# Two windowed attentions on eight cores: transposed maxima moved to another bank, sums two periods behind, and a new order of the last periods and tails

## The chip, the cores and the metric

The kernel runs on the eight cores of one Trainium2 chip (trn2). Each core works on its own two images and no core waits for another. The metric is the device time in microseconds of the slowest core. A core has five engines that run their own instruction streams and wait for each other through semaphores: TensorE (PE in the profile, with its weight loads as PEld), VectorE (DVE), ScalarE (ACT), GpSimd (POOL) and SyncE (SP), which here issues the DMAs. TensorE, VectorE and ScalarE reach PSUM; TensorE's clock is granted at one of two levels, 1.2 or 2.4 GHz, and the profile shows the mean of it as a share of the full one.

## What is computed

Two residual blocks, each a group norm and an attention over 14 x 14 tokens with 12 heads of 16 channels. Layer 0 has plain projections with low-rank additions; layer 1 has a depthwise 3 x 3 convolution and a layer norm per head on q, k and v, and adds q to the result. Both have relative position terms.

```
# layer 0, x: (16, 14, 14, 192)
qkv = x @ qkv_w.T + qkv_b;  q, v get x @ la.T @ lb.T added
attn = einsum('bqd,bkd->bqk', q * scale, k) + rel_h + rel_w
out  = softmax(attn) @ v;   return out @ proj_w.T + proj_b
# layer 1
q, k, v = layer_norm(dwconv3x3(part of x @ w_qkv.T + b_qkv, w_pool), g, b)
attn = einsum('bqc,bkc->bqk', q * scale, k) + rel_h + rel_w
o = softmax(attn) @ v + q;  return o @ w_proj.T + b_proj
# the whole
x = x + layer0(_gn(x));  x = x + layer1(_gn(x))      # _gn: 32 groups
```

## The kernel before

Each core holds its two images (`G = 2`) channel-major as `xT` (96 channels by 2 by 196 tokens). The head of the program loads and transposes them, applies the first group norm, makes q, k and v and the position rows, and copies q, k and rows into `q_aug` and `k_aug` by SyncE's DMAs (10 moves per image and layer), so that one matmul with 128 rows gives scores with their position terms.

**Attention** (`attention_steps`, an order written out by hand for TensorE; the loops in the `attention` functions of VectorE, ScalarE and GpSimd follow it). The heads of an image are taken in pairs (`PAIRS = 6`), two pairs make a part (`PARTS = 3`, so six parts 0 to 5 over both images), four heads make a quad (`QUADS = 3`). A step can be:

- `first` and `scores`: scores of a pair (only the first two) or of one head, queries on the partitions, so that VectorE can take each row's maximum (`maxima`, 0.56 us of VectorE per head) into `neg_max`. `scores` use the two buffers of `bank_a` in turn.
- `max`: TensorE transposes the maxima of a part (two matmuls with the identity) and ScalarE's `save_max` copies them into rows of `q_aug`, so that the next product has the maximum already taken off.
- `scoresT`: scores of a pair again, keys on the partitions; ScalarE's `softmax` takes the exponential into `probs`. `scoresT` uses `bank_b0` for even pairs and `bank_b1` for odd ones.
- `values`: a quad's `probs` times v, with a column of ones that gives the sums, into `bank_c`. ScalarE's `take_attn` copies it to `attn`. VectorE's `normalise` transposes the sums, takes the reciprocal and transposes back (three instructions, about 1.0 us); GpSimd multiplies (0.60 us) and gives `attn_ready`.
- `project`: `w_o` times a normalised quad. In layer 0 three quads of an image are summed into two tiles, and VectorE's `residual0` adds them to `xT`; in layer 1 they go to `y_tile`, onto which `residual` (the q, bias and skip terms) has been put.

Before, `max` writes to `bank_b0` too, so it waits until the softmax of the even pair has emptied it, and `scoresT` waits until `save_max` has. In part `n`, VectorE takes two maxima, the sums of quad `n - 1`, then two more maxima. The last parts of the list hold no more scores, and projections and, in layer 1, the `residual` steps of image 0 stand there.

**Between the attentions**: per image `residual0`, `statistics`, `mean` (TensorE), spread, `var` (TensorE), `rstd` (ScalarE), `apply` (VectorE). Image 0's `mean` stands ahead of the last projection of image 1, image 1's `var` behind `output_bias`. Then `tokens_qkv(t, i)` (t = 0, 1, 2 for q, k, v), `convolve(t)`, on VectorE `channel_sums`, `centre`, `variance`, `scale`, on TensorE `channels(t)` (a transposition back), on VectorE `channels_q` and `channels_k`, and `relative`. `convolve(2)` and two `residual` steps of image 1 stand ahead of attention 1.

`keep_warm` issues matmuls on a tile of zeros, whose number for each place stands in the table `WARM`. They compute nothing.

## Time and profile before

| | |
|---|---|
| time before, median of 3 runs | 129.88 us (128.9 to 131.29) |
| the profiled execution's own time | 129.74 us |
| its span, slowest core (core 7) | 127.7 us |
| busy on core 7: TensorE, VectorE, ScalarE, GpSimd | 112.0, 74.8, 57.3, 23.0 us |
| chain that ended last, by engine | PE 58%, DVE 19%, issue 8%, ACT 8%, DMA 3%, POOL 2% |
| maxima on VectorE (L842) | 40 x 558 ns |
| exponentials on ScalarE (L1079) | 24 x 824 ns |

The profile follows one execution on one core with the start and duration of each instruction, what it waited for and the clock that TensorE was granted. Busy time alone does not say what bounds: matmuls are pipelined and their modelled ends overlap. What counts is which wait ends last at each place.

### The profile page before, as it was taken

The page shows a single profiled execution, that of the slowest core. Times are in us where ns is not written, and L with a number is a line of the kernel's source. Part 1 is how long each engine was busy: PE and PEld are TensorE (multiplying, and loading weights), DVE is VectorE, ACT ScalarE, POOL GpSimd, SP SyncE. Part 2 cuts the span into 40 slices and gives each one's busy share as a digit, 9 for nine tenths or more (in the row PEclk, how much of TensorE's full clock was granted, in tenths as well). Part 3 has the DMA queues.
Part 4 walks back from the last instruction along what each step waited for, and adds up shares of the span by engine and source line. Part 5 has one row for each costly group of instructions (what it writes and reads, how often), then busy time and mean ns, then how long its engine had stood idle before and what let it go on. Part 6 is the DMA issues. An engine that isn't in the chain of part 4 may idle for free.

```text
span 127.7 us, 2392 instructions; the slowest of 8 cores (124.3 to 127.7 us)
## 1 busy us (share of the span) xinstructions
PE 112.0 (88%) x920; PEld 85.7 (67%) x920; DVE 74.8 (59%) x192; ACT 57.3 (45%) x97; POOL 23.0 (18%) x34
## 2 busy tenths in 40 slices
PE   6998999927899998982999999999998789999960
PEld 2553559916677776842577979898695667798730
DVE  5957128506465996454722276799468668963251
ACT  0518574610367877610113051574304878754620
POOL 8970060000000111111000000510006601210110
PEclk9996899998569999999689999999999999999997
DMA  3881007457559860010000000074556000000011
GB/s 86 188 223 51 0 25 212 132 148 223 160 140 272 257 213 10 8 15 9 0 0 0 5 0 0 0 215 142 180 172 191 0 5 3 0 5 0 0 47 47
DMA packets 7050, 10.80 MB, mean 85 GB/s; under 512 B 847, under 2 KB 6209, under 8 KB 7040
## 3 DMA queue, kind: packets, MB, share of 16 engines
q1 hardware_dynamic: 7040, 10.66, 29.6%
q8 instruction: 7, 0.11, 0.3%
q14 instruction: 3, 0.02, 0.1%
HBM read 4.56 MB, written 0.30 MB: 38 GB/s over the span
## 4 chain that ended last, share of the span: by engine, by line
PE 58%; DVE 19%; issue 8%; ACT 8%; DMA 3%; POOL 2%; DVEq 0%
PE bank_b L457 7%; PE bank_a L502 5%; PE bank_b L686 4%; PE bank_b L535 4%; PE bank_a L561 4%; PE bank_a L665 4%; PE bank_c L553 4%; PE bank_b L526 4%; PE bank_b L490 4%; ACT probs L1079 3%; PE bank_a L584 3%; PE bank_a L457 3%; DMA q_aug<-rel 3%; DVE rel L821 3%; ACT q_aug L1057 3%
## 5 line engine op out<-in xcount | busy, mean ns | idle before, releaser
L842 DVE TENSOR_REDUCE neg_max<-bank_a 98x2 f32<-98x392 f32 x40 | 21.0, 558 | 7.5 <-PE bank_a L502 7.1
L1079 ACT ACTIVATE probs<-bank_b 98x784 f32<-98x784 f32 x24 | 19.1, 824 | 11.0 <-PE bank_b L535 10.8
L1215 POOL TENSOR_TENSOR attn<-attn,sums 128x196 f32<-128x196 f32 x11 | 6.6, 600 | 55.2 <-DVE sums L867 55.2
L502 PE MATMUL bank_a<-k_aug,q_aug 128*98 128x196 f32 x80 | 15.2, 290 | 0.7 <-ACT y_ahead L1198 0.4
L535 PE MATMUL bank_b<-q_aug,k_aug 128*98 128x196 f32 x96 | 14.1, 273 | 1.6 <-ACT q_aug L1057 1.6
L457 PE MATMUL bank_b<-idle 128*128 128x512 bf16 (+1 forms) x47 | 13.3, 414 | 1.5 <-DVE idle L967 1.2
L502 PEld LDWEIGHTS bank_a<-k_aug,q_aug 128*98 128x98 f32 x80 | 10.7, 180 | 4.9 <-DVE neg_max L842 2.6
L1057 ACT ACTIVATE q_aug<-bank_b 4x784 fp32r<-4x784 f32 x12 | 9.7, 809 | 8.9 <-PE bank_b L526 8.9
L535 PEld LDWEIGHTS bank_b<-q_aug,k_aug 128*98 128x98 f32 x96 | 11.4, 173 | 2.3 <-ACT q_aug L1057 2.2
L553 PE MATMUL bank_c<-probs,v_aug 128*32 128x196 f32 x192 | 11.3, 334 | 0.0
L490 PEld LDWEIGHTS bank_b<-full,rel_w 96*84 96x84 f32 x112 | 9.8, 162 | 0.7 <-DVE full L953 0.4
L490 PE MATMUL bank_b<-full,rel_w 96*84 96x56 f32 x112 | 10.1, 257 | 0.0
L860 DVE STREAM_TRANSPOSE sums_t<-attn 128x224 f32<-128x224 f32 x12 | 4.9, 406 | 8.1 <-issue 7.0
L457 PEld LDWEIGHTS bank_b<-idle 128*128 128x128 bf16 x47 | 4.7, 112 | 5.7 <-issue 2.5
L526 PE MATMUL bank_b<-head_consts,neg_max 98*4 98x98 f32 x48 | 6.6, 266 | 1.2 <-ACT probs L1079 0.9
L584 PE MATMUL bank_a<-attn,w_o 128*96 128x196 f32 x24 | 5.1, 342 | 2.9 <-POOL attn L1215 2.9
L553 PEld LDWEIGHTS bank_c<-probs,v_aug 128*32 128x32 f32 x192 | 6.2, 109 | 1.2 <-issue 0.5
L1044 ACT ACTIVATE rel<-bank_b 84x392 fp32r<-84x392 f32 x8 | 5.3, 668 | 3.0 <-PE bank_b L490 3.0
L1108 ACT ACTIVATE rstd<-bank_c,eps_gn 96x2 f32<-96x2 f32 (+1 forms) x3 | 0.8, 261 | 12.4 <-PE bank_c L478 12.4
L849 DVE TENSOR_REDUCE neg_max<-bank_b 98x4 f32<-98x784 f32 x4 | 3.7, 972 | 4.3 <-PE bank_b L511 4.3
L584 PEld LDWEIGHTS bank_a<-attn,w_o 128*96 128x96 f32 x24 | 3.5, 162 | 4.0 <-POOL attn L1215 3.4
L821 DVE TENSOR_TENSOR rel<-bank_b,rel 84x392 fp32r<-84x392 f32 x8 | 5.3, 694 | 1.4 <-ACT rel L1044 1.4
(114 smaller groups left out, 184.1 us busy)
## 6 DMA issues: line engine op xcount, KB each, us to landing
conv_w<-in_conv_taps SPq DMA_DIRECT2D x3, 771.8 KB
q_aug<-rel SPq DMA_DIRECT2D x16, 128.6 KB
q_aug<-high SPq DMA_DIRECT2D x8, 147.0 KB
k_aug<-high SPq DMA_DIRECT2D x8, 147.0 KB
q_aug<-low SPq DMA_DIRECT2D x4, 147.0 KB
k_aug<-low SPq DMA_DIRECT2D x4, 147.0 KB
w_o<-in_w_o SPq DMA_DIRECT2D x2, 288.0 KB
w_qkv<-in_w_qkv SPq DMA_DIRECT2D x1, 432.0 KB
```

The source lines that it names most:

```text
L457: mm(tile[:], idle[:, 0:128], idle[:, 0:tile.shape[-1]], start=True, stop=True)
L490: ins = mm(tile_b(use)[0:REL_ROWS, k, n * IC * W:(n + 1) * IC * W], rel_w[:, 2 * layer + axis, H - 1 - at:2 * H - 1 - at, :], src, start=T ...
L502: ins = mm(tile_a(use)[0:HALF, z * T:(z + 1) * T], q_aug[:, n // 2, i, n % 2, z * HALF:(z + 1) * HALF], k_aug[:, n // 2, i, n % 2, :], sta ...
L526: ins = mm(tile_b(use)[0:2 * FP, 0, z * HALF:(z + 1) * HALF], neg_max[:, i, f, z], ident[0:HALF, 0:HALF], start=True, stop=True)
L535: ins = mm(tile_b(use)[0:HALF, m, z * T:(z + 1) * T], k_aug[:, p, i, m, z * HALF:(z + 1) * HALF], q_aug[:, p, i, m, :], start=True, stop=True)
L553: ins = mm(tile_c(quad)[32 * j:32 * j + 32], v_aug[:, z, i, 4 * q + j, :], probs[:, (2 * quad + j // 2) % PROBS, j % 2, z, :], start=(z == ...
L584: ins = mm(tile_a(use)[0:CK, 0:T], w_o[0][:, q, c * CK:(c + 1) * CK], attn[:, i, q, 0:T], start=(q == 0), stop=(q == QUADS - 1))
L821: ins = v.tensor_tensor(lo[:, k].bitcast(F32R), src[:, k], hi[:, k], ALU.subtract)
L842: v.tensor_reduce(neg_max[:, i, n // 4, :, n % 4], tile_a(use)[0:HALF, 0:2 * T].rearrange("p (z t) -> p z t", z=2), AX_X, ALU.max, negate= ...
L1057: s.activation(q_aug[0:2 * FP, f * FP:(f + 1) * FP, i], tile_b(use)[0:2 * FP, 0, 0:T].unsqueeze(1).unsqueeze(1).to_broadcast([2 * FP, FP, ...
L1079: s.activation(probs[0:HALF, pair % PROBS].rearrange("p m z t -> p m (z t)"), tile_b(use)[0:HALF, :, 0:2 * T], ACT.Exp).then_inc(b_done_of ...
L1215: v.tensor_tensor(attn[:, i, q, 0:T], attn[:, i, q, 0:T], sums[:, q, 0:T], ALU.mult).then_inc(attn_ready, 1)
```

## The change

`max` goes to columns 196 to 391 of `bank_c` with semaphores of its own, `max_full` and `max_done`; `scoresT` waits for `max_done`, and for image 1 `max` also waits for `attn_taken`. On ScalarE `save_max` of the next part stands ahead of the odd pair's softmax, `take_attn` between the two softmaxes. VectorE takes the sums of quad `part - 2` (`LAG = 2`) ahead of the four maxima of a part. The last two parts are written anew: `values` (1,0) ahead of the last `max`, and three of the projections behind the last `values`. Layer 0's last quad is multiplied by VectorE. Image 1's projection of layer 0 goes to `bank_b`. In layer 1 the `residual` steps go to tiles of their own ahead of and at the start of attention, ScalarE copies them to `y_ahead` for both images, and VectorE adds them at the end. The group norm of layer 1 takes both images' steps in turn, all behind the projections. `output_bias` and `tokens_qkv(1, 0)` change places with their neighbours. SyncE's waits for q and k of layer 1 are per image. The `WARM` table has other numbers.

```diff
-WARM = {..., ("aug", 0): 0, ("max", 0): 6, ("mean", 1): 3, ("var", 1): 1, ("xn", 1): 2, ("conv", 0): 4, ("conv", 1): 4,
-        ("conv", 2): 5, ("ln", 0): 1, ("ln", 1): 4, ("rel", 1, 0): 1, ("rel", 1, 1): 0, ("aug", 1): 0, ("max", 1): 6}
+WARM = {..., ("aug", 0): 8, ("max", 0): 6, ("mean", 1, 0): 2, ("mean", 1, 1): 5, ("var", 1, 0): 0, ("var", 1, 1): 1,
+        ("xn", 1): 3, ("conv", 0): 0, ("conv", 1): 0, ("conv", 2): 4, ("ln", 0): 7, ("ln", 1): 4, ..., ("max", 1): 3}
...
-    for part in range(parts - 1):
+    for part in range(parts - 2):
         fill = [("scores", i, n) for i, n in later_heads(part)]
-        fill += [None] * (2 * FP - len(fill))
-        if part == parts - 3 and layer:
-            fill[2:4] = [("residual", 0, 0), ("residual", 0, 1)]
-        if part == parts - 2:
-            fill[0:3] = [("project", 0, q) for q in range(QUADS)]
+        last = part == parts - 3
         steps += [("max", *divmod(part + 1, PARTS)), ("values", *divmod(part - 1, QUADS)) if part else None,
-                  fill[0], fill[1], ("scoresT", *divmod(2 * part + 2, PAIRS)),
-                  fill[2], ("scoresT", *divmod(2 * part + 3, PAIRS)), fill[3]]
-    steps += [("values", 1, 1), ("project", 1, 0), ("values", 1, 2), ("project", 1, 1)]
-    steps += [("mean", 0, 0), ("project", 1, 2), ("var", 0, 0)] if layer == 0 else [("project", 1, 2)]
+                  fill[0], fill[1], ("scoresT", *divmod(2 * part + 2, PAIRS))]
+        steps += [("values", 1, 0), ("max", 1, 2)] if last else [fill[2]]
+        steps += [("scoresT", *divmod(2 * part + 3, PAIRS)), ("project", 0, 0) if last else fill[3]]
+    steps += [("scoresT", 1, 4), ("scoresT", 1, 5), ("values", 1, 1), ("values", 1, 2), ("project", 0, 1), ("project", 0, 2)]
+    steps += [("project", 1, q) for q in range(QUADS)]
+    if layer == 0:
+        steps += [("mean", 0, 0), ("mean", 1, 0), ("var", 0, 0), ("var", 1, 0)]
...
+        def tile_max(layer, i, f):
+            return bank_c[0:2 * FP, (part_of(layer, i, f) + 1) % 2, T:2 * T]
...
             def load_k_high(layer, i):
-                sp.wait_ge(k_high_ready, 2 * layer + 2)
+                sp.wait_ge(k_high_ready, (G + 1 + i) if layer else 2)
...
             def transpose_max(layer, i, f):
-                use = ("max", layer, i, f)
-                b_wait_free(pe, use)
+                part = part_of(layer, i, f)
...
+                if i:
+                    pe.wait_ge(attn_taken, part - 2)
...
-            group_norm_mean(1, 1, 1)
-            output_bias()
-            group_norm_var(1, 1, 1)
             tokens_qkv(0, 0)
             tokens_qkv(0, 1)
+            tokens_qkv(1, 0)
             convolve(0)
-            tokens_qkv(1, 0)
             tokens_qkv(1, 1)
+            output_bias()
             convolve(1)
...
+            pe.wait_ge(out_w_ready, 1)
+            project_residual(0, 0)
             convolve(2)
-            pe.wait_ge(out_w_ready, 1)
-            for z in range(2):
-                project_residual(1, z)
+            project_residual(0, 1)
             attention(1)
...
-                for part in range(G * PARTS - 1):
-                    heads = [NH * i + n for i, n in later_heads(part)]
-                    maxima(layer, heads[0:2])
-                    if layer == 0 and part == 1:
+                for part in range(G * PARTS - 2):
+                    if layer == 0 and part == LAG:
                         dve.wait_ge(sums_padded, 1)
-                    if part:
-                        normalise(layer, *divmod(part - 1, QUADS))
-                    maxima(layer, heads[2:4])
+                    if part >= LAG:
+                        normalise(layer, *divmod(part - LAG, QUADS))
+                    maxima(layer, [NH * i + n for i, n in later_heads(part)])
+                for quad in range(G * PARTS - 2 - LAG, G * QUADS):
+                    normalise(layer, *divmod(quad, QUADS))
+                dve.wait_ge(sums_ready, (layer + 1) * G * QUADS)
+                take_wait(1)
+                v.tensor_tensor(attn[:, 1, 2, 0:T], attn[:, 1, 2, 0:T], sums[:, 2, 0:T], ALU.mult
+                                ).then_inc(last_attn_ready, 1)
                 if layer == 0:
-                    for c in range(2):
-                        residual0(0, c)
-                    normalise(layer, 1, 1)
-                    statistics(1, 0)
-                    group_norm_spread(1, 0, 1)
-                    normalise(layer, 1, 2)
-                    for c in range(2):
-                        residual0(1, c)
-                    statistics(1, 1)
-                    group_norm_apply(1, 0, 1)
+                    for i in range(G):
+                        for c in range(2):
+                            residual0(i, c)
+                        statistics(1, i)
+                    for i in range(G):
+                        group_norm_spread(1, i, 1)
+                    for i in range(G):
+                        group_norm_apply(1, i, 1)
                 else:
...
+                    for i in range(G):
+                        add_ahead(i)
...
-                for part in range(G * PARTS - 1):
+                save_max(layer, 0, 1)
+                softmax(layer, 0, 2)
+                for part in range(1, G * PARTS - 2):
                     save_max(layer, *divmod(part + 1, PARTS))
-                    if part:
-                        take_attn(layer, *divmod(part - 1, QUADS))
-                    for p in range(FP):
-                        softmax(layer, *divmod(FP * (part + 1) + p, PAIRS))
+                    softmax(layer, *divmod(2 * part + 1, PAIRS))
+                    take_attn(layer, *divmod(part - 1, QUADS))
+                    softmax(layer, *divmod(2 * part + 2, PAIRS))
+                take_attn(layer, 1, 0)
+                save_max(layer, 1, 2)
+                for p in range(PAIRS - 3, PAIRS):
+                    softmax(layer, G - 1, p)
```

TensorE's last periods in layer 1, before, from the second `scoresT` of image 1's second part on. L535 is `scoresT`, L597 to L601 a `residual`, L526 the transposed maxima of the last part, L553 `values`, L614 `project`.

```order
L535 MATMUL bank_b<-q_aug,k_aug 98x196 x4
L597 MATMUL bank_a<-w_oq,full 98x192
L599 MATMUL bank_a<-head_consts,xT 98x96 x2
L601 MATMUL bank_a<-w_oq,full 98x192
L526 MATMUL bank_b<-head_consts,neg_max 4x98 x2
L553 MATMUL bank_c<-probs,v_aug 32x196 x8
L614 MATMUL bank_a<-w_o,attn 98x192 x4
L535 MATMUL bank_b<-q_aug,k_aug 98x196 x4
L614 MATMUL bank_a<-w_o,attn 98x192 x2
L535 MATMUL bank_b<-q_aug,k_aug 98x196 x4
L553 MATMUL bank_c<-probs,v_aug 32x196 x8
L614 MATMUL bank_b<-w_o,attn 98x192 x2
```

The same place of the changed kernel, whose L566 is `scoresT`, L584 `values`, L556 the maxima and L640 `project`.

```order
L566 MATMUL bank_b<-q_aug,k_aug 98x196 x4
L584 MATMUL bank_c<-probs,v_aug 32x196 x8
L556 MATMUL bank_c<-head_consts,neg_max 4x98 x2
L566 MATMUL bank_b<-q_aug,k_aug 98x196 x4
L640 MATMUL bank_a<-w_o,attn 98x192 x2
L566 MATMUL bank_b<-q_aug,k_aug 98x196 x8
L584 MATMUL bank_c<-probs,v_aug 32x196 x16
L640 MATMUL bank_a<-w_o,attn 98x192 x4
L640 MATMUL bank_b<-w_o,attn 98x192 x6
```

The residuals are gone from here, one projection of two matmuls stands between the `scoresT`, and five follow the last `values`.

TensorE behind the last `values` of layer 0, before. L553 is `values`, L584 `project`, L457 are warm-ups, L466 `mean`, L476 and L478 `var`, L709 `output_bias`.

```order
L553 MATMUL bank_c<-probs,v_aug 32x196 x8
L584 MATMUL bank_a<-attn,w_o 96x196 x2
L457 MATMUL bank_b<-idle 128x512 x3
L466 MATMUL bank_c<-mv,chan_consts 96x2
L584 MATMUL bank_a<-attn,w_o 96x196 x2
L457 MATMUL bank_b<-idle 128x512
L476 MATMUL bank_c<-mv,chan_consts 96x2
L478 MATMUL bank_c<-gd_sq,chan_consts 96x2
L457 MATMUL bank_b<-idle 128x512 x3
L466 MATMUL bank_c<-mv,chan_consts 96x2
L709 MATMUL bank_c<-w_o,head_consts 32x192 x3
L457 MATMUL bank_b<-idle 128x512
```

And in the changed kernel: L584 is `values`, L614 `project`, L485 are warm-ups, L494 `mean`, L501 and L503 `var`.

```order
L584 MATMUL bank_c<-probs,v_aug 32x196 x16
L614 MATMUL bank_a<-attn,w_o 96x196 x4
L614 MATMUL bank_b<-attn,w_o 96x196 x6
L485 MATMUL bank_b<-idle 128x512 x2
L494 MATMUL bank_c<-mv,chan_consts 96x2
L485 MATMUL bank_b<-idle 128x512 x5
L494 MATMUL bank_c<-mv,chan_consts 96x2
L501 MATMUL bank_a<-mv,chan_consts 96x2
L503 MATMUL bank_a<-gd_sq,chan_consts 96x2
L485 MATMUL bank_b<-idle 128x512
```

All projections now precede both means, and `output_bias` has left the place.

ScalarE inside attention 0, from the second `save_max` on, before: L1057 is `save_max`, L1071 `take_attn`, L1079 `softmax`.

```order
L1057 ACTIVATE q_aug<-bank_b 4x2x392
L1079 ACTIVATE probs<-bank_b 98x784 x2
L1057 ACTIVATE q_aug<-bank_b 4x2x392
L1071 ACTIVATE attn<-bank_c 128x196
L1079 ACTIVATE probs<-bank_b 98x784 x2
```

The same in the changed kernel, where L1081, L1101 and L1109 are these three.

```order
L1081 ACTIVATE q_aug<-bank_c 4x2x392
L1109 ACTIVATE probs<-bank_b 98x784
L1081 ACTIVATE q_aug<-bank_c 4x2x392
L1109 ACTIVATE probs<-bank_b 98x784
L1101 ACTIVATE attn<-bank_c 128x196
L1109 ACTIVATE probs<-bank_b 98x784
```

The softmax of the odd pair now stands behind the next part's `save_max`.

## Rows read from the trace of the kernel before

**Rows 1.** The page's first line.

```profile
span 127.7 us, 2392 instructions; the slowest of 8 cores (124.3 to 127.7 us)
```

**Rows 2.** Stretches of core 7: length, busy by engine, TensorE's granted clock, DMA.

```profile
29.10:38.00 8.90, 7.97 (x46) 6.13 (x46) 5.29 (x9) 3.28 (x4) 0.00 (x0) 0.62 0.61 166
...
60.60:65.90 5.30, 5.30 (x26) 2.88 (x25) 2.53 (x12) 0.80 (x4) 0.00 (x0) 0.68 0.00 0
...
95.30:104.10 8.80, 7.14 (x61) 5.64 (x59) 6.90 (x12) 5.53 (x9) 4.23 (x6) 1.00 0.27 81
104.10:112.20 8.10, 7.75 (x97) 5.99 (x97) 6.49 (x19) 6.83 (x12) 1.20 (x2) 1.00 0.01 3
112.20:121.80 9.60, 9.57 (x102) 7.59 (x101) 3.99 (x14) 4.69 (x8) 1.23 (x3) 1.00 0.01 2
```

**Rows 3.** TensorE in order of time, layer 0: start, length, instruction, idle before.

```profile
29.15 0.96 PE L511 MATMUL bank_b<-k_aug,q_aug 128*98 128x196 f32 x8 [2.84 <-DMA q_aug<-rel]
...
38.07 0.58 PE L535 MATMUL bank_b<-q_aug,k_aug 128*98 128x196 f32 x4 [0.20 <-ACT q_aug L1057]
...
45.85 0.42 PE L526 MATMUL bank_b<-head_consts,neg_max 98*4 98x98 f32 x3
...
54.57 0.87 PE L553 MATMUL bank_c<-probs,v_aug 128*32 128x196 f32 x16
...
59.98 0.90 PE L584 MATMUL bank_a<-attn,w_o 128*96 128x196 f32 x4 [2.27 <-POOL attn L1215]
```

**Rows 4.** TensorE in order of time, layer 1.

```profile
102.83 0.58 PE L535 MATMUL bank_b<-q_aug,k_aug 128*98 128x196 f32 x4 [0.35 <-ACT q_aug L1057]
...
110.62 0.42 PE L526 MATMUL bank_b<-head_consts,neg_max 98*4 98x98 f32 x3
...
116.42 1.54 PE L614 MATMUL bank_a<-w_o,attn 128*98 128x192 f32 x8
117.67 0.66 PE L535 MATMUL bank_b<-q_aug,k_aug 128*98 128x196 f32 x4
...
120.91 0.87 PE L553 MATMUL bank_c<-probs,v_aug 128*32 128x196 f32 x16
...
123.77 0.89 PE L614 MATMUL bank_b<-w_o,attn 128*98 128x192 f32 x4 [0.46 <-DVE attn L908]
```

**Rows 5.** VectorE in order of time: the sums of two successive quads.

```profile
106.84 0.41 DVE L860 STREAM_TRANSPOSE sums_t<-attn 128x224 f32<-128x224 f32 x1
...
109.92 0.41 DVE L860 STREAM_TRANSPOSE sums_t<-attn 128x224 f32<-128x224 f32 x1
```

**Rows 6.** The chain that ended last, in order of time: start, length, what.

```profile
65.32 0.17 PE bank_c L478 x2
...
65.94 1.31 PE bank_a L665 x8
...
68.99 0.86 PE bank_b L457 x4
69.86 2.75 PE bank_b L686 x32
...
93.61 0.37 PE bank_a L597 x2
...
95.65 0.39 PE bank_b L511 x4
```

**Rows 7.** VectorE in order of time, between the attentions.

```profile
60.59 0.75 DVE L872 SCALAR_TENSOR_TENSOR xT<-bank_a,chan_consts,xT 96x196 f32<-96x196 f32 x2 [1.34 <-PE bank_a L584]
...
62.20 0.64 DVE L811 TENSOR_SCALAR xn_pad<-xT,gm,rstd 96x196 f32<-96x196 f32 x2
...
66.14 0.67 DVE L811 TENSOR_SCALAR xn_pad<-xT,gm,rstd 96x196 f32<-96x196 f32 x2 [2.81 <-ACT rstd L1111]
...
79.04 0.96 DVE L922 TENSOR_REDUCE ln_sum<-bank_b 98x48 f32<-98x768 f32 x1 [0.37 <-PE bank_b L686]
...
96.06 1.86 DVE L849 TENSOR_REDUCE neg_max<-bank_b 98x4 f32<-98x784 f32 x2 [0.41 <-PE bank_b L511]
```

183 lines of the change are left out of this document (97 added, 86 removed).

## The prediction

> **What bounds the kernel now.** The page's first line comes first [rows 1]: the slowest core, core 7, took 127.7 us and the fastest 124.3. The stretches by engine then show the granted clock [rows 2]: on core 7 TensorE had 0.62 of its full clock at 29.1 to 38.0 us and 0.68 at 60.6 to 65.9, that is 1.2 GHz for most of each, and 1.00 in both halves of attention 1. Ahead of the first dip TensorE had waited 2.84 us for the DMA of `q_aug`, ahead of the second 2.27 us for GpSimd [rows 3]. The program falls into a head (to 29.15), attention of layer 0, a middle with group norm, projections and convolutions, attention of layer 1, and an end. TensorE's order of time gives the places in both attentions [rows 3, 4]. In the steady periods VectorE has no gap: it begins the sums of one quad at 106.84 and of the next at 109.92, and fills the 3.08 us between with one quad and four maxima [rows 5]. In the last periods it has few maxima left and TensorE sets the time: busy 9.57 of 9.60 us at 112.2 to 121.8 [rows 2].
>
> **The change, part by part** (core 7, since the slowest core gives the time).
>
> *Warm-ups ahead of attention 0.* Eight 512-column matmuls go into the wait of 2.84 us [rows 3]. Four of them took 0.86 us at the full clock [rows 6], so eight take 1.7, end before the DMA lands and delay nothing. From the first scores to the scores of the third pair (`scoresT` 2) it takes 8.92 us in layer 0 (29.15 to 38.07) and 7.18 in layer 1 (95.65 to 102.83), at clocks of 0.62 and 1.00 [rows 2, 3, 4, 6]. If the clock stays up, layer 0 gets layer 1's pace: 1.7 us less. The other end is nothing: 1.1 us without matmuls remain, and no row shows whether such a gap lets the clock fall. I take 1.7, because a TensorE wait of 0.35 us in attention 1 leaves the clock at 1.00 and the two dips stand behind waits of over 2 us [rows 2, 3, 4]; 1.1 is nearer to the first. The Trainium skill, "TensorE: Matmul & The Clock Gate", Part 1, has the throttled clock as the default, which activity lifts. Taken strictly the remaining gap brings the default back, this term is 0 and the total 122.0.
>
> *Transposed maxima in `bank_c`, the rotated order on ScalarE, sums two periods behind.* Before, `max` waits for the softmax that empties `bank_b0`, and `scoresT` for `max`. That wait goes. But VectorE's work per period is the same (four maxima and one quad), the sums only begin a period instead of splitting it, and its 3.08 us remain the bound [rows 5]. From `scoresT` 2 to the maxima of part 4 it took 7.78 us (38.07 to 45.85) and 7.79 us (102.83 to 110.62) [rows 3, 4]. I place the instructions anew with the durations of the rows and get 7.7: 0.1 us less per layer. Two heads of maxima and two quads still lie ahead of the last reductions, as before.
>
> *Last periods.* From the maxima of part 4 to the end of the last `values`: 9.6 us in layer 0 (45.85 to 55.44), 11.15 us in layer 1 (110.62 to 121.78) [rows 3, 4]. Three projections leave this stretch (`project` (0,1), (0,2), (1,0)) for the time behind it; two cost 1.25 us (116.42 to 117.67, [rows 4]), so three 1.9. In layer 1 two residuals leave it too, 2.04 us together (93.61 to 95.65, [rows 6]). Taken off: 7.7 and 7.2 us. VectorE, whose last reductions `max` (1,2) waits for, and ScalarE behind it give a chain of their own, placed from durations of maxima, sums, `save_max` and softmax: 2.85 to the last reduction (half a pair of maxima, a quad, two maxima), 0.45 to the transposed maxima, 1.1 for `scoresT` and a projection, 0.6 until ScalarE has the scores of pair 4, 1.55 for two softmaxes, 0.75 for `values`: 7.3. I take 7.3 in both: 2.3 and 3.85 us less. If TensorE had never been the bound here, it would be nothing.
>
> *Tail of layer 0.* From the last `values` (55.44) to the first `tokens_qkv` (65.94) it took 10.5 us [rows 3, 6], part of it at 0.68 of the clock, and with `output_bias` ahead of image 1's `var`. Now five projections (3.2 us) follow each other and cover the sums and the last multiplication, which VectorE does instead of GpSimd; by layer 1's end that is ready 2.0 us behind the last `values` (121.78 to 123.77, [rows 4]). From there VectorE is the path: residual and statistics of one image 1.61 us (60.59 to 62.20, [rows 7]), of two 3.2; 0.25 for the spread; 0.2 for `var`; from there over `rstd` to the end of `apply` 0.8 + 0.65 (65.32 to 66.14, and 0.64 at 62.20, [rows 6, 7]); 0.2 for issue between them. 2.0 + 3.2 + 0.25 + 0.2 + 1.45 + 0.2 = 7.3 us, 3.2 less. The warm-ups between the means (1.5 us) lie beside residual and statistics. Then three `tokens_qkv` of 1.31 and three warm-ups (0.65) stand ahead of `convolve(0)`: 4.6 against 3.9 us (65.94 to 69.86), 0.7 lost. `convolve(0)` starts 1.7 + 0.1 + 2.3 + 3.2 - 0.7 = 6.6 us earlier.
>
> *Middle.* VectorE's chain behind `convolve(0)` is not shortened: it began the next `channel_sums` 9.2 us after the convolution's start (69.86 to 79.04), having waited 0.37 for `convolve(1)` [rows 6, 7]. That convolution now ends 8.0 us after the first one's start (2.75 + 1.31 for tokens + 1.0 for the bias + 2.9), before the chain needs it: 0.37 less. Seven warm-ups instead of one ahead of `channels(0)` keep `channels_q` 0.15 longer. Shift at `channels_q`: -6.8. The addition to `w_oq` and the scaling of `w_o` move into waits of VectorE for ScalarE's root and square (0.7 and 0.8 us) and cost nothing; without that cover, 0.9 together.
>
> *Start of layer 1.* One `residual`, 1.02 us [rows 6], now stands ahead of `convolve(2)`, with four warm-ups for five (-0.2); the convolution waited 0.25 us for ScalarE anyway. It starts 0.57 us later, and behind it VectorE is the path without a gap: channel sums, centring, first maxima at 96.06 [rows 7]. So +0.57, although TensorE's first scores come earlier. The second residual and those of image 1 lie beside VectorE's work. With the waits per image the `k_aug` loads may be asked for earlier, but SyncE's queue still issues the `rel` moves then, and nobody waits for them sooner: nothing.
>
> *End.* After the last `values` TensorE now runs four projections, 2.55 us, before the last one, which before began 2.0 us after it (121.78 to 123.77, waiting for VectorE, [rows 4]): +0.6. The two copies of `y_tok` on ScalarE become two additions on VectorE, beside those projections.
>
> **The sum:** -6.8 (to `channels_q`) + 0.57 - 0.1 - 3.85 + 0.6 = -9.6 us; 127.7 becomes 118.1. The profiled execution took 129.74 us, 2.04 more than its span, and stands 0.14 below the median of 129.88. 118.1 + 2.04 + 0.14 = 120.3 us.
>
> **The rivals.** *The low clock comes back*, at the start of attention 0 (1.7 us) or in layer 0's tail (at most 5.3 x 0.32 = 1.7, [rows 2]), where TensorE still waits for VectorE. For it: the gaps are shortened, not closed. Against it: warm-ups stand in all of them. 122.0 us with one of them; 123.7 with both.
>
> *The last periods do not shrink.* The matmuls taken out are moved, and if ScalarE or VectorE set these periods I have counted a gain twice. For it: TensorE's records overlap, so a full row is no proof that it is the bound. Against it: the chain of 7.3 us worked out above. A third of 6.15 us lost gives 122.4, half 123.4, all of it 126.5.
>
> *ScalarE's new order makes it slower.* `save_max` of the next part now stands ahead of a softmax that may be ready, and behind that softmax wait `take_attn`, `values` and the probabilities' buffers. Should the transposed maxima come late, each of the ten periods grows by the wait. ScalarE is busy 6.83 of 8.10 us at 104.1 to 112.2 [rows 2], so about 0.5 us per period is idle, and about that is what I place the wait at. It decides at 9.6 / 10 = 0.96 us more per period, a period of 4.05 us; a period of 4.3 us gives 120.3 + 12 = 132.3. The Trainium skill, "TensorE: Matmul & The Clock Gate", specification table, calls ScalarE's queue strict first-in-first-out; by that rule nothing can pass the waiting `save_max`, which is what this rival needs, and the rows agree in that no ScalarE instruction stands out of program order.
>
> *The moves cancel* (the waits only change names; a period bound by VectorE swallows what TensorE gives): 127.5 to 131.
>
> **Chances.** As worked out, 118.2 to 121.6: 0.62. Low clock again: 0.16. Last periods shrink by half or less: 0.13. Cancelled: 0.06. Slower through ScalarE's order: 0.03. The low end: the fastest core took 3.4 us less than core 7 [rows 1], at most 1.7 of them by the second dip, which my sum has already taken away; if no core is held up in the head, 1.7 to 2.1 us more come off, 118.2. The high end, 123.6, takes in the clock's rival and the third of the last-periods rival in which half or less is lost: 0.81 in all. A measurement of this kernel tells about 2% (2.6 us) from no change. Faster by more than that: 0.91; within it: 0.06; slower: 0.03.
>
> **What would show it.** In the new profile: clock near 1.00 at 29 to 36 us and 7.2 us from the first scores to the third `scoresT`; periods of 3.1 us with a gapless VectorE; 7.3 us from the maxima of part 4 to the last `values` in both layers; 7.3 us from there to `tokens_qkv`; `channels_q` near 73.2; `convolve(2)` about 0.6 us later, counted from `channels_q`, than before; the last projection 2.6 us after `values`. Wrong would be: ScalarE waiting for `max` over 0.6 us per period, VectorE idle within periods, or TensorE at half clock after 29 us.

## The result and the profile after

The changed kernel takes 119.82 us (median of 4 runs, 119.63 to 120.24); the kernel before took 129.39 us beside it (128.26 to 131.29). The ratio is 0.929, 95% interval 0.921 to 0.937: 7% faster. The profiled execution took 119.63 us, 2.0 more than its span. In both profiles the slowest core is one whose clock was low near 10 us, so the two spans compare like with like.

| | before, core 7 | after, core 2 |
|---|---|---|
| span, slowest core | 127.7 us | 117.6 us |
| busy: TensorE, VectorE, ScalarE, GpSimd | 112.0, 74.8, 57.3, 23.0 | 107.8, 76.2, 56.9, 22.4 |
| `scoresT` 2 to the maxima of part 4, layer 0, layer 1 | 7.78, 7.79 | 7.46, 7.45 |
| from there to the end of the last `values` | 9.6, 11.15 | 7.42, 7.42 |
| last `values` to `tokens_qkv` | 10.5 | 7.19 |

The page of the changed kernel, its head, the granted clock over 40 slices and the chain by engine:

```profile
span 117.6 us, 2402 instructions; the slowest of 8 cores (115.5 to 117.6 us)
...
PEclk9997699999999999999999999999999999999999
...
PE 60%; DVE 25%; issue 7%; ACT 4%; POOL 1%; DVEq 0%; ACTq 0%
```

One low stretch is left, near 10 us, in the head that both kernels share; the two of [rows 2] are gone. The chain holds more of VectorE than before (25% against 19%). Stretches of core 2 (length; busy time of TensorE, its weight loads, VectorE, ScalarE and GpSimd; clock; DMA):

```profile
29.00:36.30 7.30, 5.57 (x47) 4.35 (x47) 5.56 (x10) 3.17 (x4) 0.00 (x0) 1.00 0.58 159
...
51.20:58.30 7.10, 6.90 (x43) 5.09 (x43) 6.08 (x31) 1.26 (x5) 0.60 (x1) 1.00 0.10 13
...
103.80:111.20 7.40, 7.00 (x98) 5.16 (x97) 4.97 (x19) 6.11 (x10) 1.80 (x3) 1.00 0.01 2
```

TensorE was busy 9.57 of 9.60 us in the last periods before [rows 2]; now 7.00 of 7.40, with ScalarE at 6.11. TensorE in order of time, core 2, beside [rows 3, 4]:

```profile
26.08 1.89 PE L485 MATMUL bank_a<-idle 128*128 128x512 bf16 x8
29.04 0.95 PE L536 MATMUL bank_b<-k_aug,q_aug 128*98 128x196 f32 x8 [1.06 <-issue]
...
36.27 0.60 PE L566 MATMUL bank_b<-q_aug,k_aug 128*98 128x196 f32 x4 [0.25 <-ACT q_aug L1081]
...
43.73 0.42 PE L556 MATMUL bank_c<-head_consts,neg_max 98*4 98x98 f32 x3
...
50.28 0.87 PE L584 MATMUL bank_c<-probs,v_aug 128*32 128x196 f32 x16 [0.15 <-issue]
...
58.34 1.57 PE L692 MATMUL bank_a<-w_qkv,xn_pad 97*126 97x192 f32 x8 [0.20 <-DVE xn_pad L839]
...
63.01 2.89 PE L713 MATMUL bank_b<-conv_in,conv_w 126*98 126x48 f32 x32
...
84.72 2.89 PE L713 MATMUL bank_c<-conv_in,conv_w 126*98 126x48 f32 x32
...
96.37 0.60 PE L566 MATMUL bank_b<-q_aug,k_aug 128*98 128x196 f32 x4 [0.25 <-ACT q_aug L1081]
...
103.82 0.42 PE L556 MATMUL bank_c<-head_consts,neg_max 98*4 98x98 f32 x3
...
110.37 0.87 PE L584 MATMUL bank_c<-probs,v_aug 128*32 128x196 f32 x16 [0.16 <-issue]
```

These starts give the table's differences: 36.27 to 43.73, 43.73 to 50.28 + 0.87, from there to 58.34. First scores to `scoresT` 2 is now 7.23 us (29.04 to 36.27) instead of 8.92. For comparison with [rows 6], two steps of the chain that ended last, where a row begins only when the one before it has ended:

```profile
58.34 1.57 PE bank_a L692 x8
...
63.17 2.73 PE bank_b L713 x32
```

VectorE on the same core:

```profile
39.09 2.20 DVE L870 TENSOR_REDUCE neg_max<-bank_a 98x2 f32<-98x392 f32 x4 [0.88 <-PE bank_a L527]
41.22 0.41 DVE L888 STREAM_TRANSPOSE sums_t<-attn 128x224 f32<-128x224 f32 x1
...
44.32 0.41 DVE L888 STREAM_TRANSPOSE sums_t<-attn 128x224 f32<-128x224 f32 x1
...
71.99 0.96 DVE L949 TENSOR_REDUCE ln_sum<-bank_b 98x48 f32<-98x768 f32 x1
73.23 1.27 DVE L980 TENSOR_SCALAR full<-bank_a,chan_consts 96x392 f32<-96x392 f32 x2 [0.29 <-PE bank_a L726]
74.43 1.00 DVE L955 SCALAR_TENSOR_TENSOR ln_x<-ln_sum,bank_b 98x384 f32<-98x384 f32 x2
75.59 1.28 DVE L1046 TENSOR_SCALAR w_o<-w_o,head_consts 128x576 f32<-128x576 f32 x1
...
89.57 1.85 DVE L877 TENSOR_REDUCE neg_max<-bank_b 98x4 f32<-98x784 f32 x2
...
114.45 0.62 DVE L941 TENSOR_TENSOR y_tok<-bank_b,y_ahead 98x192 f32<-98x192 f32 x2 [0.75 <-PE bank_b L640]
```

The period is 3.10 us (41.22 to 44.32), the 3.08 of [rows 5]. `channels_q` starts at 73.23. The last pair of additions starts 3.21 us behind the end of the last `values` (111.24), before 2.66.

### The profile page after: what moved, and what is told of

Read it like the earlier page. It is cut to its first block, busy times and chain, and to the rows that moved or that the text cites. A ratio compares the mean times of both kernels' runs of the same rounds, so it can differ in the third digit from the quotient of the medians.

```text
span 117.6 us, 2402 instructions; the slowest of 8 cores (115.5 to 117.6 us)
## 1 busy us (share of the span) xinstructions
PE 107.8 (92%) x923; PEld 84.0 (71%) x923; DVE 76.2 (65%) x196; ACT 56.9 (48%) x96; POOL 22.4 (19%) x33
## 4 chain that ended last, share of the span: by engine, by line
PE 60%; DVE 25%; issue 7%; ACT 4%; POOL 1%; DVEq 0%; ACTq 0%
DVE neg_max L870 5%; PE bank_a L485 5%; PE bank_b L485 5%; PE bank_b L713 5%; PE bank_a L592 5%; PE bank_a L692 5%; PE bank_a L527 5%; PE bank_b L515 4%; PE bank_c L584 4%; PE bank_b L566 4%; ACT q_aug L1081 3%; PE bank_c L556 2%; DVE sums_t L888 2%; PE bank_c L713 2%; PE bank_a L602 2%
## 5 line engine op out<-in xcount | busy, mean ns | idle before, releaser
L1109 ACT ACTIVATE probs<-bank_b 98x784 f32<-98x784 f32 x24 | 19.0, 808 | 2.2 <-PE bank_b L566 2.1
L566 PE MATMUL bank_b<-q_aug,k_aug 128*98 128x196 f32 x96 | 13.5, 263 | 1.7 <-ACT q_aug L1081 1.4
L527 PE MATMUL bank_a<-k_aug,q_aug 128*98 128x196 f32 x80 | 13.8, 273 | 0.7
L1081 ACT ACTIVATE q_aug<-bank_c 4x784 fp32r<-4x784 f32 x12 | 9.8, 815 | 9.4 <-PE bank_c L556 9.4
L527 PEld LDWEIGHTS bank_a<-k_aug,q_aug 128*98 128x98 f32 x80 | 9.6, 163 | 4.4 <-issue 2.4
L566 PEld LDWEIGHTS bank_b<-q_aug,k_aug 128*98 128x98 f32 x96 | 10.5, 163 | 3.1 <-ACT q_aug L1081 2.1
L584 PE MATMUL bank_c<-probs,v_aug 128*32 128x196 f32 x192 | 11.2, 334 | 0.5 <-issue 0.3
L485 PE MATMUL bank_b<-idle 128*128 128x512 bf16 x31 | 9.8, 443 | 1.2 <-DVE idle L994 1.2
L515 PE MATMUL bank_b<-full,rel_w 96*84 96x56 f32 x112 | 10.1, 257 | 0.0
L584 PEld LDWEIGHTS bank_c<-probs,v_aug 128*32 128x32 f32 x192 | 6.3, 109 | 2.2 <-issue 1.5
L485 PE MATMUL bank_a<-idle 128*128 128x512 bf16 x25 | 7.4, 439 | 0.5 <-DVE w_qk L1014 0.5
L556 PE MATMUL bank_c<-head_consts,neg_max 98*4 98x98 f32 x48 | 6.0, 247 | 0.8 <-DVE neg_max L877 0.8
L949 DVE TENSOR_REDUCE ln_sum<-bank_b 98x48 f32<-98x768 f32 x2 | 1.9, 958 | 7.1 <-PE bank_b L713 7.1
L485 PEld LDWEIGHTS bank_b<-idle 128*128 128x128 bf16 x31 | 3.2, 115 | 4.3 <-issue 1.9
L1269 POOL TENSOR_TENSOR low<-full,high 96x392 fp32r<-96x392 f32 x2 | 2.0, 1018 | 22.2 <-ACT high L1216 22.2
```

Source lines behind the costliest of these rows:

```text
L485: mm(tile[:], idle[:, 0:128], idle[:, 0:tile.shape[-1]], start=True, stop=True)
L515: ins = mm(tile_b(use)[0:REL_ROWS, k, n * IC * W:(n + 1) * IC * W], rel_w[:, 2 * layer + axis, H - 1 - at:2 * H - 1 - at, :], src, start=T ...
L527: ins = mm(tile_a(use)[0:HALF, z * T:(z + 1) * T], q_aug[:, n // 2, i, n % 2, z * HALF:(z + 1) * HALF], k_aug[:, n // 2, i, n % 2, :], sta ...
L556: ins = mm(tile_max(layer, i, f)[:, z * HALF:(z + 1) * HALF], neg_max[:, i, f, z], ident[0:HALF, 0:HALF], start=True, stop=True)
L566: ins = mm(tile_b(use)[0:HALF, m, z * T:(z + 1) * T], k_aug[:, p, i, m, z * HALF:(z + 1) * HALF], q_aug[:, p, i, m, :], start=True, stop=True)
L584: ins = mm(tile_c(quad)[32 * j:32 * j + 32], v_aug[:, z, i, 4 * q + j, :], probs[:, (2 * quad + j // 2) % PROBS, j % 2, z, :], start=(z == ...
```

## The experiments

The comparisons below use three lengths, each read from the starts of instructions on all eight cores: from VectorE's first maxima of attention 0 to the first `tokens_qkv` (A), from there to the first maxima of attention 1 (B), and from there to the last pair of additions to `y_tok` (C). They leave out the head, whose low stretch near 10 us hit from none to five cores of a profiled run, whatever the kernel. The first maxima start at 27.2 to 28.5 us on cores without it and at 29.2 to 30.5 on cores with it. Of e8's four executions, the two in which every core kept its clock took 117.81 and 118.11 us, the two in which one fell 119.47 and 119.48.

| kernel | median us | A | B | C | A+B+C |
|---|---|---|---|---|---|
| before | 129.4 to 129.7 | 34.7 to 36.0 | 30.3 | 28.4 | 93.4 to 94.7 |
| after | 119.82 | 28.7 | 31.2 | 24.9 | 84.8 |
| e1, before with warm-ups | 127.85 | 33.3 to 35.9 | 30.3 | 28.4 | 92.0 to 94.5 |
| e2, after without them | 121.57 | 28.7 to 30.4 | 31.2 | 24.9 | 84.8 to 86.6 |
| e3, sums one period behind | 130.06 | 33.8 to 34.8 | 31.2 | 29.9 to 30.4 | 95.0 to 96.4 |
| e4, projections back | 122.67 | 30.3 | 31.2 | 25.9 | 87.4 |
| e5, before with `bank_c` | 126.76 | 33.5 to 34.0 | 30.3 | 27.9 | 91.6 to 92.2 |
| e6, sums between maxima | 119.98 | 28.8 | 31.2 | 25.0 | 85.0 |
| e7, bias in the tail | 120.45 | 29.9 | 31.0 | 24.9 | 85.7 |
| e8, ScalarE's old order | 118.79 | 28.6 | 31.2 | 24.8 | 84.6 |
| e9, scaling moved | 119.42 | 28.7 | 30.8 | 24.9 | 84.4 |
| e10, four edits | 118.96 | 28.7 | 30.1 | 25.2 | 84.0 |
| e11, e10 with another order | 119.50 | 29.0 | 30.1 | 25.4 | 84.5 |
| e12, no warm-ups in the tail | 121.64 | 28.7 | 32.2 to 33.9 | 24.9 | 85.8 to 87.5 |

In e7 one core (core 2) stands apart, with 87.3: its clock was 0.53 at 69.2 to 72.8 us.

**e1 and e2: the warm-ups ahead of attention 0**, alone on the kernel before, and taken from the changed one.

```diff
 # e1, on the kernel before
-("aug", 0): 0
+("aug", 0): 8
 # e2, on the kernel after
-("aug", 0): 8
+("aug", 0): 0
```

> The kernel before with one number changed: eight warm-up matmuls ahead of attention 0 instead of none. Theory (the clock): TensorE is at its full clock at 29 to 38 us, first scores to scoresT 2 takes 7.2 us instead of 8.9, and the time falls by 1.3 to 1.7 us, to about 127.9. Rival (the 1.1 us left without matmuls are enough for the clock to fall): granted clock still near 0.6 there, time unchanged at 129.4.

> The changed kernel without the eight warm-ups ahead of attention 0. Theory (the clock, and the rest of the gain is independent of it): clock near 0.6 at 29 to 37 us, first scores to scoresT 2 back to about 8.9 us, 121.3 us. Rival (with the transposed maxima in bank_c the ramp hides the slow clock behind ScalarE): 119.8 to 120.2.

e1: 127.85 us, as expected, ratio 0.988 (0.976 to 0.999). On its core 6 `scoresT` 2 follows the first scores by 7.39 us, before 8.92 [rows 3]; TensorE in order of time:

```profile
29.07 0.95 PE L511 MATMUL bank_b<-k_aug,q_aug 128*98 128x196 f32 x8 [0.95 <-issue]
...
36.46 0.58 PE L535 MATMUL bank_b<-q_aug,k_aug 128*98 128x196 f32 x4 [0.34 <-ACT q_aug L1057]
```

It is 7.39 us on seven cores and 8.29 on core 2, whose clock was 0.51 at 31.1 to 34.6 us in spite of the warm-ups. And in e1 the second dip, behind the tail of layer 0, stood on seven cores, before on four; so A runs from 33.3 to 35.9 us over the cores, before from 34.7 to 36.0.

Core 5 of e1 had no low stretch at all and took 91.96 us for A+B+C. That is the kernel before at full clock: of the 9.87 us between 94.67 (core 7 before) and 84.80, 2.7 are the clock and 7.2 the order. e2: A is 30.1 to 30.4 us on four cores and 28.7 to 28.8 on the others: without the warm-ups the low clock costs 1.4 to 1.8 us on some cores and nearly nothing on others. The slowest core gives the time, and the cost adds to it where such a core is also late from the head, as core 4 is here. e2's executions took 119.64, 121.45, 121.70 and 121.74 us, and the first is no longer than the changed kernel's. The medians alone thus prove nothing here; the lengths of the profiled execution, core by core, do.

**e3 and e6: how far the sums stand behind.** e3 takes one period instead of two; e6 puts VectorE's sums back to their old place between the two pairs of maxima.

```diff
 # e3
-LAG = 2
+LAG = 1
 # e6
-                    if part >= LAG:
-                        normalise(layer, *divmod(part - LAG, QUADS))
-                    maxima(layer, [NH * i + n for i, n in later_heads(part)])
+                    heads = [NH * i + n for i, n in later_heads(part)]
+                    maxima(layer, heads[0:2])
+                    if part:
+                        normalise(layer, *divmod(part - 1, QUADS))
+                    maxima(layer, heads[2:4])
```

> The changed kernel with LAG = 1: VectorE takes the sums of the quad of the part just before, at the head of a part. Theory: values of that quad end about 0.5 us after VectorE would begin and take_attn stands behind a softmax, so VectorE, the bound of a period, waits some 1.7 us in each part that has sums; with three such parts a layer, and some of it taken up behind, +4 to +8 us, 124 to 128. Rival (where the sums stand does not matter, since VectorE does the same work): 119.8, periods of 3.1 us.

> The changed kernel, with VectorE's sums put back to where they stood before: those of the part just ahead, between the two pairs of maxima of a part, in place of those of two parts ahead in front of all four. With one part of distance in front of all four maxima it took 130.06 us, since VectorE then waited 1.6 to 1.7 us for take_attn in six parts. Theory (what counts is whether take_attn has ended when VectorE comes to the sums; behind two maxima, about 1.2 us later, it is still about 0.4 us late in six parts): 122 to 123 us. Rival 1 (a period is VectorE's own 3.1 us either way, the old place is late enough): 119.5 to 120.3 us. Rival 2 (each wait is passed on round the ring of engines): 125 us or more.

e3 is no faster than before (ratio 1.004, 0.999 to 1.009): 10.2 us more than the changed kernel, where I expected 4 to 8. VectorE on core 5 of e3, in order of time:

```profile
39.77 0.06 DVE L810 MEMSET scratch<- 1x1 f32 x1 [1.72 <-ACT attn L1101]
39.79 0.41 DVE L888 STREAM_TRANSPOSE sums_t<-attn 128x224 f32<-128x224 f32 x1
...
44.60 0.41 DVE L888 STREAM_TRANSPOSE sums_t<-attn 128x224 f32<-128x224 f32 x1 [1.63 <-issue]
```

and ScalarE on the same core:

```profile
42.83 0.82 ACT L1081 ACTIVATE q_aug<-bank_c 4x784 fp32r<-4x784 f32 x1 [2.48 <-PE bank_c L556]
43.55 0.80 ACT L1109 ACTIVATE probs<-bank_b 98x784 f32<-98x784 f32 x1
44.25 0.31 ACT L1101 ACTIVATE attn<-bank_c 128x196 f32<-128x196 f32 x1
```

VectorE waits 1.6 to 1.7 us for `take_attn` (L1101). That stands behind `save_max` (L1081), which waits 2.48 us for the transposes of TensorE. And these stand on TensorE behind scores whose buffer VectorE empties only after it is back from the sums:

```profile
41.38 0.42 PE L527 MATMUL bank_a<-k_aug,q_aug 128*98 128x196 f32 x2 [1.95 <-DVE neg_max L870]
```

The ring closes once per part: 4.8 us instead of 3.1. Core 5 kept its clock in attention 0, and its A is 5.1 us longer than in the changed kernel, three parts times 1.7: nothing takes any of it up. Over both layers that makes the 10.2 us. On the other seven cores the clock also fell for 3.5 us inside attention 0, where TensorE now waits, and their A is up to 1.0 us longer still. e6 lies one part behind as well, but two maxima lead: 119.98 us (118.45 to 120.23), A+B+C 0.25 longer, a period of 3.09 (sums at 39.66, 42.75, 45.84 on core 1). So the distance and the new place together are worth 0.25 us over the old place; two periods are what makes "all four maxima behind the sums" safe. I had expected 122 to 123, from a `take_attn` still 0.4 us late; it was not late at all.

**e4: three projections back in the last periods**, (0,1), (0,2), (1,0).

```diff
-    steps += [("scoresT", 1, 4), ("scoresT", 1, 5), ("values", 1, 1), ("values", 1, 2), ("project", 0, 1), ("project", 0, 2)]
-    steps += [("project", 1, q) for q in range(QUADS)]
+    steps += [("project", 0, 1), ("scoresT", 1, 4), ("project", 0, 2), ("scoresT", 1, 5), ("values", 1, 1), ("project", 1, 0),
+              ("values", 1, 2), ("project", 1, 1), ("project", 1, 2)]
```

> The changed kernel with the projections (0,1), (0,2) and (1,0) put back into the last periods, between the scoresT and the values, as before the change. Theory (TensorE sets the last periods): maxima of part 4 to the end of the last values grows from 7.4 to about 9.3 us in both layers; the end of layer 1 gives 0.6 back, the tail of layer 0, set by VectorE, nothing: +3.2, 123.0 us. Rival (VectorE and ScalarE set them, 7.3 us by their own chain, and the projections fit into TensorE's waits): the stretch stays at 7.4 to 7.8 and the time falls by the 0.6 of the end, 119.2.

122.67 us, 2.85 more than after, near the 123.0 of the theory that TensorE bounds these periods. TensorE on core 1 in layer 1:

```profile
103.14 0.42 PE L556 MATMUL bank_c<-head_consts,neg_max 98*4 98x98 f32 x3
...
106.83 1.46 PE L640 MATMUL bank_a<-w_o,attn 128*98 128x192 f32 x8
...
111.23 0.88 PE L584 MATMUL bank_c<-probs,v_aug 128*32 128x196 f32 x16
```

From the maxima of part 4 to the end of `values` 8.97 us, 1.55 more than 7.42, where 1.9 were expected. In layer 0 all of it stays (A + 1.6), in layer 1 0.6 comes back at the end (C + 1.0), since fewer projections follow.

**e5: the transposed maxima in `bank_c`, alone, on the kernel before.**

```diff
+        def tile_max(layer, i, f):
+            return bank_c[0:2 * FP, (part_of(layer, i, f) + 1) % 2, T:2 * T]
...
-                use = ("max", layer, i, f)
-                b_wait_free(pe, use)
...
+                if i:
+                    pe.wait_ge(attn_taken, part - 2)
...
-                b_wait_done(pe, ("max", layer, i, p // FP))
+                pe.wait_ge(max_done, part_of(layer, i, p // FP) + 1)
```

> The kernel before, with one edit of the change alone: the transposed maxima go through the free halves of bank_c with semaphores of their own, and no longer take turns with the second and third weight tiles in bank_b. Theory (VectorE and the exchange of maxima and sums between the engines bound a period, the bank turns do not): little, 128.9 to 129.7 us, since bank_b's turn is not what VectorE waits for in an inner period. Rival (the turns in bank_b hold TensorE's transposes back, so this edit carries a large part of the 10 us): 127 us or less.

126.76 us, ratio 0.983 (0.974 to 0.991), so more than the little that I gave it, and at the rival's number. C is 0.5 us shorter on every core, and layer 0 gives 0.9: on core 1 the way from the first maxima to the sums of quad (0,2) is 0.5 shorter, and from those to the sums of quad (1,2) it is 9.39 us (45.53 to 54.92) instead of 9.79 (46.16 to 55.95). That makes 1.4 us by order. The rest of the 2.9 is not taken apart by any run; the clock is the likely cause, as before all eight cores had the low clock in attention 0, and in e5 three had none there.

**e7: `output_bias` where it was.** What I called the last layer's tail is the tail of layer 0, whose group norm opens the last layer.

```diff
-        steps += [("mean", 0, 0), ("mean", 1, 0), ("var", 0, 0), ("var", 1, 0)]
+        steps += [("mean", 0, 0), ("mean", 1, 0), ("bias", 0, 0), ("var", 0, 0), ("var", 1, 0)]
...
-            output_bias()
             convolve(1)
```

> The changed kernel, with output_bias (6 matmuls, 1.16 us of TensorE) put into the last layer's tail between the means and the variances of the group norm, and gone from the stretch ahead of the second layer's first product. Theory (TensorE has room between means and variances only for the part that VectorE's work covers; the rest lands on the chain that ends last; the place that it left gives nothing back, since VectorE's statistics set the time there): +0.3 to +1.0 us, 120.1 to 120.8 us. Rival (TensorE idles through all of that wait, so it is free): 119.6 to 120.0 us.

120.45 us, 0.6 more; A+B+C 0.9 more. TensorE on core 1:

```profile
54.23 0.33 PE L494 MATMUL bank_c<-mv,chan_consts 96*96 96x2 f32 x2
54.49 1.16 PE L738 MATMUL bank_c<-w_o,head_consts 128*32 128x192 f32 x6
...
67.06 2.94 PE L715 MATMUL bank_b<-conv_in,conv_w 126*98 126x48 f32 x32 [0.67 <-ACT conv_in L1162]
```

All of its 1.16 us lies on the path in the tail (A + 1.2). In the place that it left, the convolution then waits 0.67 us for ScalarE, so only 0.2 to 0.3 come back: ahead of `convolve(1)` it is nearly free.

**e8: ScalarE's order as before** (both softmaxes behind `take_attn`).

```diff
                 save_max(layer, 0, 1)
                 softmax(layer, 0, 2)
+                softmax(layer, 0, 3)
                 for part in range(1, G * PARTS - 2):
                     save_max(layer, *divmod(part + 1, PARTS))
-                    softmax(layer, *divmod(2 * part + 1, PAIRS))
                     take_attn(layer, *divmod(part - 1, QUADS))
                     softmax(layer, *divmod(2 * part + 2, PAIRS))
+                    if part < G * PARTS - 3:
+                        softmax(layer, *divmod(2 * part + 3, PAIRS))
```

> The changed kernel, with ScalarE's order of before: both softmaxes of a part behind take_attn, so that the odd pair's exponentials don't stand behind the next save_max. Theory (ScalarE is not what bounds a period of 3.1 us; VectorE works without a gap): within 0.4 us, 119.5 to 120.2 us. Rival (the exponentials are then late for the transposed scores' bank and TensorE waits in each of the inner parts): 121.5 us or more.

118.79 us (117.81 to 119.48). Only 0.2 of the 1.0 us is the order (A+B+C 84.6 on every core); the rest is the head, where no core of its profiled run had the low stretch. ScalarE's rotation, which carried a rival of 132.3 in the prediction, is worth nothing, and costs 0.2.

**e9: the scaling of `w_o` moved** from behind `centre(1)` to behind `channels_k`.

```diff
             centre(1)
-            v.tensor_scalar(w_o[1][:], w_o[1][:], gv1, None, ALU.mult).then_inc(out_w_ready, 1)
             variance(1)
...
             channels_k()
+            v.tensor_scalar(w_o[1][:], w_o[1][:], gv1, None, ALU.mult).then_inc(out_w_ready, 1)
```

> The changed kernel, with VectorE's scaling of w_o taken from the place behind the channel sums of the first normalised channel tile and put behind the second one, where VectorE waits and GpSimd does not run; TensorE waits for it ahead of attention(1) instead of ahead of the first residual of image 0. In the changed kernel this one instruction took 1.28 us while GpSimd ran, in the kernel before 0.52 us. Theory (the two engines slow each other when both run, and the scaling was on VectorE's chain): the scaling takes about 0.5 us again, channels(1) starts 0.4 us earlier after channels(0), and the time falls by 0.3 to 0.5 us to about 119.4 us. Rival (the longer duration comes from the instruction's own operands or from its place in time, not from GpSimd): still 1.28 us; and if it lies on no chain, 119.8 us.

119.42 us; B is 0.4 shorter on every core. VectorE on core 2 of e9:

```profile
84.50 0.51 DVE L1051 TENSOR_SCALAR w_o<-w_o,head_consts 128x576 f32<-128x576 f32 x1
```

against 1.28 us at 75.59 in the changed kernel, where GpSimd on that core had:

```profile
74.56 2.00 POOL L1269 TENSOR_TENSOR low<-full,high 96x392 fp32r<-96x392 f32 x2 [22.22 <-ACT high L1216]
```

In the kernel before, too, it ran with GpSimd idle, on core 7:

```profile
67.23 0.52 DVE L1014 TENSOR_SCALAR w_o<-w_o,head_consts 128x576 f32<-128x576 f32 x1
```

Same instruction, same operands, 0.51 to 0.52 us at two places with GpSimd idle and 1.27 to 1.28 beside it, on all eight cores each; GpSimd's two took 2.00 us in both kernels, so only VectorE paid. No run moved GpSimd's work instead. The Trainium skill, "SBUF — State Buffer", section "Who interferes with whom", has the two engines share a pair of ports under an exclusive lock that whoever issues first holds for the whole instruction, and names `tensor_scalar` among those that can want it. The trace agrees as far as it goes: GpSimd had started first, and VectorE's instruction ended 0.3 us behind GpSimd's (76.56 and 76.87). A stand until 76.56 and then the whole 0.51 us would have ended at 77.07, so the rows do not settle whether VectorE stood still throughout.

**e10 and e11: putting the findings together.** e10 adds to e9: `convolve(2)` ahead of both residuals, three warm-ups for seven ahead of `channels(0)`, and layer 1's `project` (0,1) between the last two `scoresT`. e11 is e10 with e8's order, but its edit also has `softmax` 3 ahead of `softmax` 2, which its expectation does not say.

```diff
 # e10, with e9's
-("ln", 0): 7
+("ln", 0): 3
...
-    steps += [("scoresT", 1, 4), ("scoresT", 1, 5), ("values", 1, 1), ("values", 1, 2), ("project", 0, 1), ("project", 0, 2)]
+    steps += [("scoresT", 1, 4), ("project", 0, 1) if layer else None, ("scoresT", 1, 5), ("values", 1, 1), ("values", 1, 2),
+              None if layer else ("project", 0, 1), ("project", 0, 2)]
...
-            project_residual(0, 0)
             convolve(2)
+            project_residual(0, 0)
             project_residual(0, 1)
 # e11
                 save_max(layer, 0, 1)
+                softmax(layer, 0, 3)
                 softmax(layer, 0, 2)
```

> The changed kernel with four edits that the traces point to: the scaling of w_o moved as in the run before this one; convolve(2) ahead of both residuals of image 0; three warm-ups in place of seven ahead of channels(0); and, in layer 1, the projection (0,1) ahead of the last transposed scores instead of behind the last values. Theory: -0.4 for the scaling, -0.5 for convolve(2), -0.45 for the projection that no longer follows the last values, -0.15 for the warm-ups: 118.3 us. Rival (the projection delays the last transposed scores by its own 0.6 us and the residuals land in front of the first scores): 119.4 us or more.

> The kernel of the run before this one with ScalarE's order of the kernel before: both softmaxes of a part behind take_attn. On the changed kernel this order alone took 0.2 us off the stretch from the first maximum to the last token addition (84.80 to 84.60 us). Theory (the two are independent): 0.2 us less than the run before, about 118.1 us. Rival (the earlier projection in the last period then meets the softmax that comes later, and TensorE waits): 118.6 us or more.

e10: 118.96 us (117.65 to 119.31), ratio to before 0.919 (0.913 to 0.926), between the 118.3 of the theory and the 119.4 of the rival. A+B+C is 0.85 shorter on every core, where 1.5 were expected. B gives 1.11, as expected. But C is 0.26 longer. TensorE on core 1:

```profile
85.50 1.03 PE L537 MATMUL bank_b<-k_aug,q_aug 128*98 128x196 f32 x8
86.37 0.49 PE L627 MATMUL bank_a<-w_oq,full 97*98 97x192 f32 x2
...
88.24 0.48 PE L528 MATMUL bank_a<-k_aug,q_aug 128*98 128x196 f32 x2
```

The first scores come earlier, but two residuals still stand between them and the next scores, so these follow the first maxima (86.21) by 2.03 us instead of 1.52: 0.5 given back. The projection nets 0.26, not 0.45: 0.29 lost ahead of the last `values`, 0.55 gained behind. e11 took 0.55 us longer than e10; in layer 0 the transposed scores of pair 4 then wait 0.50 us for ScalarE. That is the rival's number, but with two softmaxes exchanged beside the order it is no test of it: what the mere order would give on top of e10 was not measured. The intervals of e10 and of the changed kernel overlap as ratios; the lengths on eight cores do not (83.93 to 84.01 against 84.79 to 84.84).

**e12: the changed kernel without the eleven warm-ups in the tail of layer 0.**

```diff
-("mean", 1, 0): 2, ("mean", 1, 1): 5, ("var", 1, 0): 0, ("var", 1, 1): 1, ("xn", 1): 3
+("mean", 1, 0): 0, ("mean", 1, 1): 0, ("var", 1, 0): 0, ("var", 1, 1): 0, ("xn", 1): 0
```

> The changed kernel without the eleven warm-up matmuls in the tail of layer 0 (around the means, the variances and the first token projections). Without them TensorE has gaps of about 1.1, 0.5 and 1.0 us there, in place of the waits of over 2 us that stood ahead of the low clock in the kernel before. Theory (gaps of about 1 us in a stretch that is otherwise busy don't bring the low clock): clock 1.00 at 56 to 66 us, and 119.6 to 120.2 us. Rival (they do, as in the kernel before): 0.6 to 0.7 of the clock for some 5 us behind the tail on most cores, and 121.3 to 121.8 us.

121.64 us: the rival's number, and the theory fell. B is longer on every core, by 1.0 us on four, 2.1 on two and 2.6 on two. TensorE on core 0, in order of time:

```profile
54.23 0.33 PE L494 MATMUL bank_c<-mv,chan_consts 96*96 96x2 f32 x2
55.81 0.33 PE L494 MATMUL bank_c<-mv,chan_consts 96*96 96x2 f32 x2 [1.24 <-DVE mv L822]
...
57.88 7.47 PE L692 MATMUL bank_a<-w_qkv,xn_pad 97*126 97x192 f32 x24 [0.91 <-DVE xn_pad L839]
65.19 2.89 PE L713 MATMUL bank_b<-conv_in,conv_w 126*98 126x48 f32 x32
```

and the same stretch as a window, with its clock:

```profile
57.90:65.20 7.30, 7.30 (x25) 7.30 (x26) 0.47 (x2) 0.98 (x2) 0.00 (x0) 0.54 0.00 0
```

The three `tokens_qkv` take 7.3 us at 0.54 of the clock; in the changed kernel they and three warm-ups took 4.7 (58.34 to 63.01). Ahead of that TensorE had waited 1.24 and 0.91 us, with only two-column matmuls between. On the eight cores these waits are 1.24 to 1.25 and 0.8 to 0.9 us long; on two cores the clock fell already between the two, on the others from the end of the second to 1.5 us behind it.

## Why the prediction was right, and where its steps were not

The time (120.3 predicted, 119.82 measured) and the case (about 7% faster, as worked out) came true, and the sum of -9.6 us stands against -10.1 of span (127.7 to 117.6). Of the 9.87 us between the slowest cores, 7.2 are order. Three runs measure parts of that: e4 the projections (2.6), e5 `bank_c` (1.4, on the kernel before), e7 `output_bias` (0.9). The rest, the residuals taken out of layer 1's last periods and the new order of the tail, is read from the rows alone. Step by step:

- *Warm-ups ahead of attention 0*, -1.7: 7.23 us instead of 8.92, as said, and e1 (seven of eight cores) and e2 (four cores) show it from both sides. The reason given was weaker than the result. I argued from a wait of 0.35 us in attention that a gap of 1.1 us is harmless. In the head it is, behind eight warm-ups; in the tail e12 shows waits of about 1 us that lose the clock. The runs don't separate how long a gap is from what stands around it. Without the tail's warm-ups the rival of the low clock, given 0.16, would have been the case: 122.0 worked out, 121.64 measured.
- *`bank_c` and the periods*, -0.1 per layer: measured -0.32 and -0.34, and e5 gives 0.5 per attention for `bank_c` alone, 0.9 in layer 0. The failed step is "its 3.08 us remain the bound": that holds for the inner periods (3.10), but in the first ones VectorE still waits for scores, 0.88 us at 39.09, and before:

```profile
41.12 1.04 DVE L842 TENSOR_REDUCE neg_max<-bank_a 98x2 f32<-98x392 f32 x2 [1.15 <-PE bank_a L502]
```

There TensorE's wait for bank `b` counted (e5). The sums two periods behind are worth 0.25 us against the old place (e6), ScalarE's rotation nothing (e8); a wrong distance costs 10 us (e3).

- *Last periods*, 7.3 us in both: 7.42 in both. That the three projections lengthened them is shown by e4, at 1.6 us instead of 1.9; the residuals' part in layer 1 has no run of its own. In layer 0 the prediction had two sums, 7.7 for TensorE and 7.3 for VectorE's chain, and took the shorter one without a reason; it came out near the measured value, which is luck.
- *Tail of layer 0*, 7.3: 7.19. VectorE is the path, and e7 shows that `output_bias` in it costs its whole 1.16 us. Then 4.83 us to `convolve(0)` (58.34 to 63.17), said 4.6; it starts 6.7 us earlier (69.86 to 63.17), said 6.6.
- *Middle*: `channels_q` at 73.23, as said (73.2), with two errors of 0.1 us that cancel: `convolve(0)` came 0.1 earlier than said, and `channels_q` 10.06 us behind it, said 9.95. The wait of 0.37 us is gone, and the channel sums came 0.36 earlier (8.82 us behind the convolution instead of 9.18), as said. The seven warm-ups held `channels_q` longer than the 0.15 set down: it stands 1.24 us behind those sums instead of 0.99. And "move into waits of VectorE ... and cost nothing" failed for the scaling of `w_o`: there GpSimd runs, it took 1.28 us instead of 0.52, and what lay behind came 0.4 us late (e9).
- *Start of layer 1*, +0.57: `convolve(2)` came 0.88 us later behind `channels_q` (11.49 us instead of 10.61), yet the first maxima only 0.31 (16.34 instead of 16.03). Before, on core 7:

```profile
90.64 2.97 PE L686 MATMUL bank_c<-conv_in,conv_w 126*98 126x48 f32 x32 [0.25 <-ACT conv_in L1130]
```

e9 takes the scaling away; on its core 2 `convolve(2)` starts at 84.62, and on VectorE:

```profile
73.54 1.27 DVE L980 TENSOR_SCALAR full<-bank_a,chan_consts 96x392 f32<-96x392 f32 x2 [0.29 <-PE bank_a L726]
...
89.48 1.85 DVE L877 TENSOR_REDUCE neg_max<-bank_b 98x4 f32<-98x784 f32 x2
```

So 0.41 of the 0.88 is the scaling and 0.47 the residual, and without the scaling the first maxima come 15.94 us behind `channels_q`, 0.1 sooner than before. The residual, set down at +0.57, cost nothing, and the +0.31 comes from the scaling, set down at nothing; that something near the term's size came out at all is luck. The failed step is "VectorE is the path without a gap": the row itself had a wait of 0.41 us for TensorE's first scores [rows 7]. Those now come in time, which takes up most of the residual's delay.

- *End*, +0.6: +0.55 (2.66 to 3.21 us).

The -0.5 us by which the sum was off is thus 0.25 of periods in layer 1, 0.26 at the start of layer 1, 0.1 behind the last addition, less 0.1 for the last periods. The low end of 118.2 stood for a head that holds up no core; runs of e8 without it reached 117.81.

## What to carry to other kernels

Where a period is set by one engine, look at the last periods and the tail apart: there another engine is the bound, and moving its work behind the last product that others wait for pays, while the rotation within the periods does not. Where the program orders of three engines form a ring, one instruction that stands too early for the others costs its wait anew in every period (1.7 us each, e3). Before putting an instruction into an engine's wait, look what the neighbouring engines run at that time.

## What the runs showed of the hardware

- A VectorE `tensor_scalar` of 128 x 576 float32 took 0.51 us alone and 1.28 us while GpSimd's `tensor_tensor` ran, whose own time stayed at 2.00 us for two (e9, after).
- TensorE's clock fell to 1.2 GHz on all eight cores around waits of about 1.24 and 0.9 us with two-column matmuls between them (e12), and stayed at 2.4 GHz behind one of 1.06 us that followed eight 512-column matmuls (after, 29.04). This is no rule: on core 2 of e1 it fell at 31.1 us, behind the same warm-ups and a wait of 0.93 us. Without those eight the same program on the same chip differed by 1.4 to 1.8 us from core to core (e2).
- The same holds in the head: the low stretch near 10 us hit five cores of e9's profiled run and none of e8's, and starts the attention about 2 us later on a core that it hits.
